# A two-layer graph attention kernel: where the order check, the padded targets and the zeros of the counts are read and written

**Trace summary.** The page is one execution under the profiler, slowest core; times in us unless marked ns, Lnnn a source line. Parts: engine busy times, 40 slices in busy tenths (PEclk is TensorE's granted clock), DMA queues, the critical chain, the costliest instruction groups (busy, mean ns, idle before and its releaser), DMA issues.

```text
span 7219.2 us, 124042 instructions
## 1 busy us (share of the span) xinstructions
PE 4813.1 (67%) x27808; PEld 3615.3 (50%) x27808; DVE 4226.8 (59%) x11608; ACT 3640.4 (50%) x9859; POOL 5032.3 (70%) x5319
## 2 busy tenths in 40 slices
PE   3677777777777777777777665665666665666655
PEld 3455555555555555555555434554544544445442
DVE  4666666666666666666666343565565665555645
ACT  2344444444444445444444444665666556556544
POOL 1777777777777777777777427777777777777750
PEclk8555555555555555555555555575575665665765
DMA  4222222222222222222222232222222222232223
GB/s 122 55 57 54 56 56 56 55 55 56 56 56 54 56 56 56 54 56 56 56 55 55 46 82 61 50 63 63 54 60 61 59 58 58 63 69 49 61 43 103
DMA packets 366150, 431.67 MB, mean 60 GB/s; under 512 B 198107, under 2 KB 264557, under 8 KB 364607
## 3 DMA queue, kind: packets, MB, share of 16 engines
q0 software_dynamic: 169600, 268.99, 18.8%
q1 hardware_dynamic: 192789, 152.65, 7.9%
q10 hardware_dynamic: 3250, 4.80, 0.2%
HBM read 350.77 MB, written 76.33 MB: 59 GB/s over the span
## 4 chain that ended last, share of the span: by engine, by line
POOL 69%; issue 23%; PE 3%; DMA 2%; SPq 1%; DVE 0%; POOLq 0%; ACT 0%; DVEq 0%; ACTq 0%
POOL big L692 69%; PE bank L1258 1%; PE bank L1031 1%; DMA y_d<-room 1%; DMA out_dram<-room 0%; PE bank L1096 0%; DMA room<-y_d 0%; PE bank L1259 0%; SPq L436 0%; PE bank L1255 0%; SPq L474 0%; SPq L471 0%; PE bank L1270 0%; SPq L447 0%; DMA table<-zeros 0%
## 5 line engine op out<-in xcount | busy, mean ns | idle before, releaser
L692 POOL DMA_INDIRECT big<-table,c_idx x5300 | 5016.8, 947 | 1966.4 <-issue 1614.6
L1096 PE MATMUL bank<-room,big 128*98 128x64 f32 x10600 | 1848.9, 354 | 0.5
L781 ACT ACTIVATE side<-bank 64x512 bf16<-64x512 f32 (+1 forms) x1484 | 800.3, 539 | 2062.5 <-PE bank L1061 1976.7
L1096 PEld LDWEIGHTS bank<-room,big 128*98 128x98 f32 x10600 | 1737.6, 267 | 36.9 <-ACT big L769 22.6
L769 ACT ACTIVATE big<-big,c_w 128x97 f32<-128x97 f32 x5300 | 1515.4, 366 | 0.1
L1061 PE MATMUL bank<-ident,room 128*64 128x128 f32 x5300 | 1356.2, 401 | 133.0 <-ACT side L781 77.3
L1181 PE MATMUL bank<-ident,c_v 128*25 128x128 f32 x212 | 86.9, 410 | 1364.7 <-DVE c_v L1553 1364.7
L1061 PEld LDWEIGHTS bank<-ident,room 128*64 128x64 f32 x5300 | 777.4, 164 | 336.1 <-issue 175.5
L1122 PE MATMUL bank<-arena 128*125 128x250 bf16 x1952 | 647.3, 434 | 243.8 <-DVE arena L1451 208.7
L1451 DVE TENSOR_TENSOR arena<-bank,arena 125x500 f32 x976 | 662.5, 679 | 218.5 <-DVE arena L1451 84.2
L1181 PEld LDWEIGHTS bank<-ident,c_v 128*25 128x25 f32 x212 | 24.9, 117 | 1420.8 <-DVE c_v L1553 1373.3
(11 more groups left out here) (250 smaller groups left out, 5711.3 us busy)
## 6 DMA issues: line engine op xcount, KB each, us to landing
big<-table,c_idx POOLq DMA_INDIRECT x5300
counts_d<-arena SPq DMA_DIRECT2D x122, 390.6 KB
big<-table SPq DMA_DIRECT2D x125, 193.4 KB
a_win<-table SPq DMA_DIRECT2D x1060, 0.5 KB
arena<-counts_d SPq DMA_DIRECT2D x5, 3125.0 KB
room<-y_d SPq DMA_DIRECT2D x75, 187.5 KB, 2.4
t_int<-dst_pad SPq DMA_DIRECT2D x636, 12.5 KB
table<-room SPq DMA_DIRECT2D x50, 193.4 KB
```

What stands on the lines that cost most here:

```text
L692: pool.indirect_dma_start(rows[:, r, t, :], None, table, bass.IndirectOffsetOnAxis(ap=c_idx[:, r, t:t + 1], axis=0)).then_inc(ring["gather ...
L781: act.activation(onehot_t[0:W, k % TURN_BUFS, 0:n * P], psX[0:W, 0:n * P], ACT.Copy).then_inc(s["onehot_copied"], 1)
L1096: last = pe.matmul(bank_sum[PAIR[r]][0:SUMS, k * W:(k + 1) * W], rows[:, r, t, 0:SUMS], onehot[:, r, t, :], start=(t % GT == 0), stop=(t % ...
```

**Timings so far.**

| what | value |
|---|---|
| time, median of 3 | 7215.49 us (7215.12 to 7217.5) |
| the profiled execution: its own time | 7221.24 us |
| the profiled execution: span | 7219.2 us |
| GpSimd busy, of the span | 5032.3 us, 70% |
| gathers L692 | 5300, 947 ns each, idle just before them 1966.4 us, of which issue 1614.6 us |
| TensorE (matmul) / VectorE / ScalarE busy | 67% / 59% / 50% |
| chain that ended last | GpSimd 69%, issue 23%, TensorE 3%, DMA 2%, SyncE's queue 1% |

**Computes.**

```python
N, C, E = 12500, 96, 400000          # nodes, channels, edges; dst is sorted
def _gat_conv(x, src, dst, W, a_src, a_dst, b, n_nodes):
    h = x @ W.T
    alpha_s, alpha_d = h @ a_src, h @ a_dst
    e = _leaky(alpha_s[src] + alpha_d[dst], 0.2)
    m = segment_max(e, dst)
    ex = exp(e - m[dst])
    alpha = ex / segment_sum(ex, dst)[dst]
    return segment_sum(h[src] * alpha[:, None], dst) + b
# src, dst are extended by one self loop per node
h = relu(layernorm(x))
g = leaky(graph_norm(gat_conv(h, ..., W1, ...)), 0.01)
g = graph_norm(gat_conv(g, ..., W2, ...))
out = x + leaky(g + h, 0.01)
```

**Modification.** The order check reads `dst` once (`row_v`), with the first element of each following row of 3200 as one column (`row_next[:, 0:1]`), and compares within the row. The writes of `dst_pad` and the zero fill of `counts_d` go behind the first loads of windows in layer 1, and SyncE and VectorE wait for them ahead of their first turns. The first three chunks read their targets from `dst` (two transfers more in chunk 0).

```diff
             sp.wait_ge(s["consts_made"], 1)
-            sp.dma_start(dst_pad[1:E + 1].rearrange(...), dst.rearrange(...)).then_inc(s["pad_written"], 16)
-            sp.dma_start(dst_pad[0:1]..., minus[0:1, 0:1]).then_inc(s["pad_written"], 16)
-            sp.dma_start(dst_pad[E + 1:E + 2]..., minus[0:1, 1:2]).then_inc(s["pad_written"], 16)
+            sp.dma_start(row_v[0:NCH, :].bitcast(I32), dst.rearrange("(c e) -> c e", e=CE)).then_inc(s["check_in"], 16)
+            sp.dma_start(row_next[0:NCH - 1, 0:1].bitcast(I32), dst[CE:E].rearrange("(c e) -> c e", e=CE)[:, 0:1], ...).then_inc(s["check_in"], 16)
+            sp.dma_start(row_next[NCH - 1:NCH, 0:1].bitcast(I32), dst[E - 1:E]...).then_inc(s["check_in"], 16)
             sp.dma_start(table[N:N + W, :], zeros[0:W, 0:ROW]).then_inc(s["pad_written"], 16)
-            sp.wait_ge(s["pad_written"], 64)
-            sp.dma_start(row_v[0:NCH, :].bitcast(I32), dst_pad[0:E]...).then_inc(s["check_in"], 16)
-            sp.dma_start(row_next[0:NCH, :].bitcast(I32), dst_pad[1:E + 1]...).then_inc(s["check_in"], 16)
...
+                def load_first(c):
+                    since(sp, "prep_made", c)
+                    # src, then dst shifted by 0, +1 and -1, from the inputs; chunk 0: the -1 row in three transfers
...
                 for c in range(3):
-                    load_indices(0, c)
+                    load_first(c) if l == 0 else load_indices(0, c)
                 if l == 0:
                     load_columns()
                 all_landed(sp, "table_written", NW, l + 1)
+                if l == 0:
+                    sp.wait_ge(s["pad_written"], 16)
                 for c in range(2):
                     load_windows(0, c)
+                if l == 0:
+                    # the three writes of dst_pad
...
+                    sp.wait_ge(s["acc_clear"], 1)
+                    sp.dma_start(counts_d[:, DLOW * KN // 4:DCAP * KN // 4], acc[...]).then_inc(s["zero_filled"], 16)
+                    sp.wait_ge(s["pad_written"], 64)
+                    sp.wait_ge(s["zero_filled"], 16)
                 if l == 0:
                     over_first(sp, turn)
...
-            sp.wait_ge(s["acc_clear"], 1)
-            sp.dma_start(counts_d[:, DLOW * KN // 4:DCAP * KN // 4], acc[...]).then_inc(s["zero_filled"], 16)
             store_windows(0)
-            sp.wait_ge(s["zero_filled"], 16)
...
-                    dve.wait_ge(s["prep_in"], 64 * (q + 1))
+                    dve.wait_ge(s["prep_in"], 64 * (q + 1) + 32)
...
                 if l == 0:
+                    dve.wait_ge(s["zero_filled"], 16)
                     over_first(dve, turn, own, 32 * RING)
...
-            dve.wait_ge(s["check_in"], 32)
-            link(dve.tensor_tensor(row_v[0:NCH, :], row_v[0:NCH, :].bitcast(I32), row_next[0:NCH, :].bitcast(I32), ALU.is_gt))
-            link(dve.tensor_reduce(viol[0:NCH, 0:1], row_v[0:NCH, :], AX, ALU.add))
+            dve.wait_ge(s["check_in"], 48)
+            own.start(dve.tensor_tensor(row_next[0:NCH, 1:CE], row_v[0:NCH, 0:CE - 1].bitcast(I32), row_v[0:NCH, 1:CE].bitcast(I32), ALU.is_gt))
+            link(dve.tensor_tensor(row_next[0:NCH, 0:1], row_v[0:NCH, CE - 1:CE].bitcast(I32), row_next[0:NCH, 0:1].bitcast(I32), ALU.is_gt))
+            link(dve.tensor_reduce(viol[0:NCH, 0:1], row_next[0:NCH, :], AX, ALU.add))
...
-            dve.wait_ge(s["zero_filled"], 16)
```

More of the change, by code:

```diff
@@ L455, in _ @@
             sp.wait_ge(s["consts_made"], 1)
-            sp.dma_start(dst_pad[1:E + 1].rearrange("(p a) -> p a", p=P), dst.rearrange("(p a) -> p a", p=P)).then_inc(s["pad_written"], 16)
-            sp.dma_start(dst_pad[0:1].rearrange("(p a) -> p a", p=1), minus[0:1, 0:1]).then_inc(s["pad_written"], 16)
-            sp.dma_start(dst_pad[E + 1:E + 2].rearrange("(p a) -> p a", p=1), minus[0:1, 1:2]).then_inc(s["pad_written"], 16)
+            sp.dma_start(row_v[0:NCH, :].bitcast(I32), dst.rearrange("(c e) -> c e", e=CE)).then_inc(s["check_in"], 16)
+            sp.dma_start(row_next[0:NCH - 1, 0:1].bitcast(I32), dst[CE:E].rearrange("(c e) -> c e", e=CE)[:, 0:1],
+                         allow_slow_non_contiguous=True).then_inc(s["check_in"], 16)
+            sp.dma_start(row_next[NCH - 1:NCH, 0:1].bitcast(I32), dst[E - 1:E].rearrange("(p a) -> p a", p=1)).then_inc(s["check_in"], 16)
             sp.dma_start(table[N:N + W, :], zeros[0:W, 0:ROW]).then_inc(s["pad_written"], 16)
-            sp.wait_ge(s["pad_written"], 64)
-            sp.dma_start(row_v[0:NCH, :].bitcast(I32), dst_pad[0:E].rearrange("(c e) -> c e", e=CE)).then_inc(s["check_in"], 16)
-            sp.dma_start(row_next[0:NCH, :].bitcast(I32), dst_pad[1:E + 1].rearrange("(c e) -> c e", e=CE)).then_inc(s["check_in"], 16)
             def store_windows(l):
@@ L542, in turn @@
                         load_head(*head)
+                def load_first(c):
+                    since(sp, "prep_made", c)
+                    sp.dma_start(t_int[0:CT, c, 0, :], src[c * CE:(c + 1) * CE].rearrange("(t p) -> t p", p=P)).then_inc(s["prep_in"], 16)
+                    for k in (1, 2):
+                        sp.dma_start(t_int[0:CT, c, k, :], dst[c * CE + k - 1:(c + 1) * CE + k - 1].rearrange("(t p) -> t p", p=P)).then_inc(s["prep_in"], 16)
+                    if c > 0:
+                        sp.dma_start(t_int[0:CT, c, 3, :], dst[c * CE - 1:(c + 1) * CE - 1].rearrange("(t p) -> t p", p=P)).then_inc(s["prep_in"], 16)
+                    else:
+                        sp.dma_start(t_int[1:CT, 0, 3, :], dst[P - 1:CE - 1].rearrange("(t p) -> t p", p=P)).then_inc(s["prep_in"], 16)
+                        sp.dma_start(t_int[0:1, 0, 3, 1:P], dst[0:P - 1].rearrange("(t p) -> t p", t=1)).then_inc(s["prep_in"], 16)
+                        sp.dma_start(t_int[0:1, 0, 3, 0:1], minus[0:1, 0:1]).then_inc(s["prep_in"], 16)
                 for c in range(3):
-                    load_indices(0, c)
+                    if l == 0:
+                        load_first(c)
+                    else:
+                        load_indices(0, c)
                 if l == 0:
@@ L548, in fast @@
                 all_landed(sp, "table_written", NW, l + 1)
+                if l == 0:
+                    sp.wait_ge(s["pad_written"], 16)
                 for c in range(2):
                     load_windows(0, c)
+                if l == 0:
+                    sp.dma_start(dst_pad[1:E + 1].rearrange("(p a) -> p a", p=P), dst.rearrange("(p a) -> p a", p=P)).then_inc(s["pad_written"], 16)
+                    sp.dma_start(dst_pad[0:1].rearrange("(p a) -> p a", p=1), minus[0:1, 0:1]).then_inc(s["pad_written"], 16)
+                    sp.dma_start(dst_pad[E + 1:E + 2].rearrange("(p a) -> p a", p=1), minus[0:1, 1:2]).then_inc(s["pad_written"], 16)
+                    sp.wait_ge(s["acc_clear"], 1)
+                    sp.dma_start(counts_d[:, DLOW * KN // 4:DCAP * KN // 4], acc[0:BLOCK, 0:(DCAP - DLOW) * KN // 4]).then_inc(s["zero_filled"], 16)
+                    sp.wait_ge(s["pad_written"], 64)
+                    sp.wait_ge(s["zero_filled"], 16)
                 if l == 0:
@@ L625, in load_inputs @@
                 over(sp, NW, lambda i, r: load(*step(i, r, RING)))
-            sp.wait_ge(s["acc_clear"], 1)
-            sp.dma_start(counts_d[:, DLOW * KN // 4:DCAP * KN // 4], acc[0:BLOCK, 0:(DCAP - DLOW) * KN // 4]).then_inc(s["zero_filled"], 16)
             store_windows(0)
-            sp.wait_ge(s["zero_filled"], 16)
             sp.wait_ge(s["flag_ready"], 1)
```

**Predicted.** The prediction took GpSimd's 5300 serial gathers to bound the kernel from the first gather on. It summed 7215.5 - 34 (window 4 earlier) + 1 (check and chunk 0) to about 7182 us, range 7176 to 7193.

**Outcome.** Run time stayed within half a per cent, down by 0.42%.

The changed kernel takes 7183.4 us (7182.07 to 7185.39, six runs), the kernel before, beside it, 7214.62 us (7211.07 to 7217.5). The ratio is 0.9958, 95% interval 0.9947 to 0.9968: 30 us less, between 23 and 38. The profiled execution after took 7182.07 us, its span is 7180.0 us.

A forecast was written before the change was run, and what follows sets the result against it.

The forecast's parts named there:

- The gathers bind, so the first gather carries the end: GpSimd: 5300 gathers, one after the other, bind from the first on; moving the first moves the end unless later gathers starve.
- The hole of 38 us on ScalarE is the queue ahead of window 0's store: ScalarE before window 4: idle 37.89 us because window 0's store waits in SyncE's queue behind two reads and the zero fill.
- Each of those transfers is worth about 12.8 us: SyncE's queue: the check's two reads and the zero fill, 400,000 x 4 bytes each, take about 12.8 us apiece; one stays ahead.
- the sum of 34: ScalarE: window 4 starts at 69 instead of 103.33 us, 34 us gained.
- Window 4 near 69, first gather near 137: ScalarE and GpSimd: window 4 starts at 69 us instead of 103.33, the first gather at about 137 instead of 170.04.
- The 1 us added for the tiny third pass of the check and the two more transfers of chunk 0: VectorE's check and chunk 0: one tiny pass and two more transfers give about 1 us back.
- The late writes land near 185 to 190, with 10 us of slack: After the first window loads: moved writes land near 185 to 190 us; VectorE's first turn waits, about 10 us slack, no gather waits.
- The rival that the prediction named: Moved writes beside the gathers land near 235, chunk 2 starts some 37 us late, time near 7220 us; no chance of its own.
- The prediction's 33 us: Whole kernel: the net gain forecast, 34 us from window 4's earlier start less about 1 us given back.

**Why the prediction was right.**

It said 7182 us, range 7176 to 7193; measured were 7183.4. Point by point:

- **The gathers bind, so the first gather carries the end.** Right. Their busy time (5017 us) and spacing didn't change; the first moved from 170.04 to 134.80 us; the span shrank by 39.2 us in the profiled pair, the median time by 31.
- **The hole of 38 us on ScalarE is the queue ahead of window 0's store.** Right, and this is the main cause of the gain: the store of window 0, whose buffer window 4 uses again, used to wait behind transfers that were not needed yet, or, as the second read, not at all. ScalarE's idle time before window 4 fell from 37.89 to 3.91 us. With the zero fill alone put back into the queue ahead of the store, 13.4 us of the gain were lost (7196.8 us); with a second load of the targets alone put back, 13.0 (7196.4 us); with the padded targets and the wait for them alone put back, 7.4 (7190.8 us). The shifts of the first gather, 13.3, 14.3 and 6.2 us, add up to 33.8 of 35.2.
- **Each of those transfers is worth about 12.8 us.** Nearly: 13.3 and 14.3 for the two that were taken away. The prediction put the start of the remaining load near 52.80 and thus took the copy of the targets and the wait behind it as one gain by position, worth 8.4 us in its sum (34 less two times 12.8); the runs show 5.2 us for the copy and 1 for the wait. So, read at the first gather, the two transfers were priced 2 us too low together and the rest 2 us too high: that the sum of 34 meets the 33.8 of the parts so closely is partly luck. It had not seen that the copy, of the same bytes, costs little more than a third of a load.
- **Window 4 near 69, first gather near 137.** 68.78 and 134.80. The 1 us added for the tiny third pass of the check and the two more transfers of chunk 0 didn't show: from window 4 to the first gather 66.0 us passed, 66.7 before.
- **The late writes land near 185 to 190, with 10 us of slack.** Cautious in size, right in kind: VectorE's first turn began at 177.84, since the moved writes drain fast (332 GB/s by all transfers together from 155 to 160 us, against 132 while the check's load ran), and chunk 2's indices were ready 18.7 us before GpSimd wanted them. The rival that the prediction named (writes at a third of their rate, chunk 2 starved, about 7220 us) didn't come up, but its mechanism is real: with two more copies and fills of the same size ahead of them, the first turn came 36.1 us later, GpSimd stood 18.31 us ahead of chunk 2, and the kernel took 7200.0 us.

The prediction's 33 us lie within the measured 23 to 38; 35.2 us at the first gather and 31 us in the medians are not told apart by this many runs.

**What to carry to other kernels.**

In this kernel each transfer that wasn't wanted yet delayed the store issued behind it in the same queue, and with it the whole kernel, by 5 to 14 us; look in the chain of waits for a small store with a long landing time and sum up the bytes issued ahead of it. Moving such a transfer under a later stage was free here only up to the first consumer that would starve: find that consumer's slack in the trace (here 18.7 us; with the first turn 36.1 us later the gathers stood still for 18.3) before piling more there. And don't price transfers by bytes alone; read the DMA share too: here 1.6 MB cost 14.3 us as a load that kept the engines a third busy, 8.8 us as a load with 128 rows in place of 125 and a share near 1, and 5.2 us as a copy within DRAM.

**What the runs showed of the hardware that was not expected.**

**A load of 125 rows kept a third of the DMA engines busy, and more of them in the queue didn't raise it.** While one 1.6 MB load from DRAM to SBUF with 125 rows held up the stores behind it (60 to 64 us), the DMA share was 0.31 at 132 GB/s; 5 of 16 would be 0.3125. In the kernel before, with two such loads and the zero fill in the queue, it was hardly higher:

```profile
70.00:76.00 6.00, 0.00 (x0) 0.00 (x0) 0.46 (x1) 0.00 (x0) 0.00 (x0) 1.00 0.33 139
```

At 128 to 139 GB/s 1.6 MB take 11.5 to 12.5 us, by estimate, near the 13.3 and 14.3 us that the fill and the second load cost. With the second load as 128 rows the two loads together showed 0.97; a copy within DRAM showed 1.01 with 128 rows as with 125. The Trainium skill, page "DMA: Bandwidth & Descriptors", section "Why a DMA increments its semaphore by 16 and not by 1", says that a transfer runs on the largest number of engines, up to 16, that divides the size of the slowest dimension on both of its sides, and that software can split a contiguous one-dimensional pattern so that it spreads over the engines. By that rule 125 rows get 5 engines and 128 get 16; the shares of the loads agree. The copy cut into 125 rows shows more than 5 engines would; whether it was split in that way no run shows. The profile's share is a mean over the engines, so which of them were busy isn't shown either. The input's first loads have 125 rows too (share 0.33 at 119 GB/s from 12 to 18 us).

**The stretch between the layers varies by itself.** GpSimd's one long wait there was 199.0 us in the profiled execution before and 195.3 after, and 195.8 to 199.6 in eight further runs with single transfers put back, moved or added, none of which edits that stretch; from GpSimd's waits by releaser (us in total, times, longest), before:

```profile
POOL big L692 <- ACT c_idx L762: 199.0, 1, 199.0
```

and after:

```profile
POOL big L712 <- ACT c_idx L782: 195.3, 1, 195.3
```

The 3.7 us between the first two lie within that scatter, so they are not counted as a gain of the change, though they are part of the 39.2 us between the two profiled spans. Why the stretch varies isn't known.
